# Next scores ahead of the last turned group in two attention stages, and half of the masks added by VectorE

### Which function is being tuned?

```python
x = x + _L0_attn_ref(ln(x), ...)                # stage 0: one head, causal
x = x + _L0_xattn_ref(ln(x), ctx, mask, ...)    # stage 1: 16 heads, mask from the input
x = x + _L0_ffn_ref(ln(x), ...)                 # stage 2: feed-forward in blocks, 4 of 16 kept
x = x + _L1_attn_ref(ln(x), ...)                # stage 3: 16 heads, no mask
x = x + _L1_xattn_ref(ln(x), ctx, tokens, ...)  # stage 4: 16 heads, rotary, mask from tokens
x = x + _L1_ffn_ref(ln(x), ...)                 # experts, 2 of 8 and a shared one

# stage 1; stages 3 and 4 have the same core
scores = einsum('bqhd,bkhd->bhqk', qh, kh) / sqrt(16)
scores = where(mask[:, None], -1e7, scores)
out = einsum('bhqk,bkhd->bqhd', softmax(scores), vh)
```

### What was edited?

In stages 1 and 3 (`overtaken`), the scores of a half go on TensorE ahead of the turn of the last group of the half before; the product with the values follows behind the projection that stood after it. VectorE copies that last group out behind its first maxima, and ScalarE copies the third group in place of the fourth. Not included is the last half of each of the two stages. Of the four mask matmuls in a half, TensorE drops two in stage 1 and one in stage 4; there VectorE adds the mask to the scores in the bank, ahead of the maxima of these groups. In stage 1 the normalisation of a later unit's input (two operations a unit) goes from VectorE to GpSimd. All arithmetic results keep their places.

```diff
-        ACT_TURNS = {1: (3, 7), 3: (3, 7), 4: (1, 3, 5, 7)}
+        ACT_TURNS = {1: (2, 6), 3: (2, 6), 4: (1, 3, 5, 7)}
+        DVE_MASKED = {1: (2, 3, 6, 7), 3: (), 4: (3, 7)}
...
+        def overtaken(U, j):
+            return stage(U) in (1, 3) and (U % PAIRS, j) != (PAIRS - 1, 1)
...
# TensorE: scores
-                    if masks is not None:
+                    added = masks is not None and n not in DVE_MASKED[f]
+                    if added:
                         mm(bank[b][:, :], idnb[:], masks[:, 2 * p + j:2 * p + j + 1, :].to_broadcast([P, 4, S]),
                            start=True, stop=False, skip_group_check=True)
...
-                                  kM[U % 2][strip, c, j, :, :], start=masks is None, stop=True,
+                                  kM[U % 2][strip, c, j, :, :], start=not added, stop=True,
...
# TensorE: half
                     scores(U, j)
...
-                if attends(Z):
+                if overtaken(Z, k):
+                    turn_probs(Z, 4 * k + 3)
+                elif attends(Z):
                     probs_times_values(Z, k)
...
                 (part0, part2)[j](U)
+                if overtaken(Z, k):
+                    probs_times_values(Z, k)
                 if f in ATT:
                     turn_probs(U, 4 * j)
...
-                if attends(U):
+                if attends(U) and not overtaken(U, 0):
                     turn_probs(U, 3)
...
# VectorE
+            def add_mask(U, n):
+                f, p = U // PAIRS, U % PAIRS
+                b, k = spot["s", U, n]
+                dve.wait_ge(filled[b], k)
+                side = {1: mb0, 4: mb1}[f][:, 2 * p + n // 4, :]
+                v.tensor_tensor(four(b), four(b), over(side, 4), ALU.add).then_inc(masked_done, 1)
...
                     for n in range(4 * j, 4 * j + 4):
-                        maxima(U, n)
+                        if n not in DVE_MASKED[f]:
+                            maxima(U, n)
+                        if n == 4 * j and overtaken(Z, k):
+                            copy_probs(Z, 4 * k + 3)
+                    for n in range(4 * j, 4 * j + 4):
+                        if n in DVE_MASKED[f]:
+                            add_mask(U, n)
+                    for n in range(4 * j, 4 * j + 4):
+                        if n in DVE_MASKED[f]:
+                            maxima(U, n)
...
-                if stage(U + 2) in (0, 1, 2, 3) and stage(U) != 0:
+                if stage(U + 2) in (0, 1, 2, 3) and stage(U) not in (0, 1):
                     x_norm(U + 2)
...
# ScalarE: exps, then half
+                if n % 4 == 3 and overtaken(*earlier(U, n // 4)):
+                    Z, k = earlier(U, n // 4)
+                    act.wait_ge(*full("pT", Z, 4 * k + 3))
...
-                if attends(Z):
+                if attends(Z) and not overtaken(Z, k):
                     copy_out(oT[k][:], "O", Z, k)
...
                     (part0, part2)[j](U)
+                if overtaken(Z, k):
+                    copy_out(oT[k][:], "O", Z, k)
...
# GpSimd: part0, with the same x_norm there
                     x_inverse(U + 2)
+                if stage(U) == 1:
+                    x_norm(U + 2)
```

More of the change, by code:

```diff
@@ L249, in program @@
         mx0_done, nmx0_done, sm0_done, ri0_done = sems("mx0_done nmx0_done sm0_done ri0_done")
-        mx_done, ri_done, kM_done = sems("mx_done ri_done kM_done")
+        mx_done, ri_done, kM_done, masked_done = sems("mx_done ri_done kM_done masked_done")
         cst_done, cmv_done, cve_done, crs_done = sems("cst_done cmv_done cve_done crs_done")
@@ L436, in scores @@
                     pe.wait_ge(drained[b], k - 1)
-                    if masks is not None:
+                    added = masks is not None and n not in DVE_MASKED[f]
+                    if added:
                         mm(bank[b][:, :], idnb[:], masks[:, 2 * p + j:2 * p + j + 1, :].to_broadcast([P, 4, S]),
                            start=True, stop=False, skip_group_check=True)
-                    sides.append((b, slice(32 * (n % 4), 32 * (n % 4) + 32)))
+                    sides.append((b, slice(32 * (n % 4), 32 * (n % 4) + 32), added))
                 for c in range(C):
-                    for b, strip in sides:
+                    for b, strip, added in sides:
                         last = mm(bank[b][:, c * T:(c + 1) * T], qT[U % 2][strip, c, j * S:(j + 1) * S],
-                                  kM[U % 2][strip, c, j, :, :], start=masks is None, stop=True,
+                                  kM[U % 2][strip, c, j, :, :], start=not added, stop=True,
                                   skip_group_check=True)
@@ L828, in part3 @@
                     center(3)
-                if attends(U):
+                if attends(U) and not overtaken(U, 1):
                     turn_probs(U, 7)
@@ L974, in residual0, with masked @@
                 last.then_inc(drained[b], 1)
+            def masked(U, n):
+                f, p = U // PAIRS, U % PAIRS
+                here = DVE_MASKED[f]
+                return (f == 4) * PAIRS * len(DVE_MASKED[1]) + p * len(here) + sum(m <= n for m in here)
+            def add_mask(U, n):
+                f, p = U // PAIRS, U % PAIRS
+                b, k = spot["s", U, n]
+                dve.wait_ge(filled[b], k)
+                side = {1: mb0, 4: mb1}[f][:, 2 * p + n // 4, :]
+                v.tensor_tensor(four(b), four(b), over(side, 4), ALU.add).then_inc(masked_done, 1)
             def maxima(U, n):
@@ L979, in maxima @@
                 dve.wait_ge(filled[b], k)
+                if n in DVE_MASKED[U // PAIRS]:
+                    dve.wait_ge(masked_done, masked(U, n))
                 v.tensor_reduce(mx[n % 4][:], four(b), AX.X, ALU.max, negate=True).then_inc(mx_done, 1)
@@ L1246, in half @@
                 f = stage(U)
+                Z, k = earlier(U, j)
                 if f in ATT:
                     for n in range(4 * j, 4 * j + 4):
-                        maxima(U, n)
+                        if n not in DVE_MASKED[f]:
[8 more added lines that the diff above has]
+                            maxima(U, n)
                 elif f == 0 and j == 0:
@@ L1655, in x_inverse, with x_norm @@
                         1.0 + EPS if stage(W) == 4 else None)
+            def x_norm(W):
+                p = W % PAIRS
+                pool.wait_ge(rstd_done, W + 1)
+                pool.wait_ge(*full("c0" if stage(W - 4) == 0 else "xT", W - 4))
+                for j in two:
+                    last = g.tensor_scalar(xn[W % 4][:, j, :], xs(p, j), mv[W % 2][:, j, 0:1], rstd[W % 2][:, j:j + 1],
+                                           ALU.subtract, ALU.mult)
+                last.then_inc(xn_done, 1)
             def masked_keys(W, name, *what):
```

### What did one profiled run look like?

One profiled execution on the slowest core, in us unless ns is written; L12 is line 12 of the kernel. 1 busy time (PEld: TensorE's weight loads), 2 busy tenths in 40 slices (PEclk: granted clock), 3 DMA queues, 4 the chain that ended last, 5 costly groups with the idle time before them and its releaser, 6 DMA issues.

```text
span 807.1 us, 16936 instructions
## 1 busy us (share of the span) xinstructions
PE 771.3 (96%) x6093; PEld 624.1 (77%) x6093; DVE 502.7 (62%) x1386; ACT 422.6 (52%) x1254; POOL 312.7 (39%) x441
## 2 busy tenths in 40 slices
PE   7999999999999999999999999999999989999998
PEld 6887777777788888877777777777777767878876
DVE  4675677677622343147667766677788886566655
ACT  2445677677532223337776766666655676423320
POOL 3232222222233222323222226566678744616550
PEclk9999999999999999999999999999999999999999
DMA  8902233422052236000000003000000001235538
GB/s 315 374 2 73 73 81 112 100 73 74 1 144 73 73 80 138 14 0 2 2 1 2 1 2 118 15 14 15 14 15 28 27 28 39 81 85 166 159 118 312
DMA packets 57569, 61.46 MB, mean 76 GB/s; under 512 B 21296, under 2 KB 48176, under 8 KB 56464
## 3 DMA queue, kind: packets, MB, share of 16 engines
q1 hardware_dynamic: 54080, 51.03, 21.2%
q0 software_dynamic: 3408, 9.34, 3.4%
HBM read 31.10 MB, written 29.27 MB: 75 GB/s over the span
## 4 chain that ended last, share of the span: by engine, by line
PE 65%; ACT 11%; DVE 7%; POOL 6%; issue 5%; DMA 2%; another core or an unknown queue 1%; SPq 1%; POOLq 0%; DVEq 0%
PE pj L368 11%; PE pj L361 8%; PE pj L454 8%; PE ov L530 7%; PE sc L517 7%; ACT pr L1461 6%; PE sc L443 6%; POOL routed_y L1721 5%; PE ov L465 4%; PE sc L438 3%; PE pj L355 3%; DVE mx L980 2%; PE ov L368 2%; ACT qT L1468 1%
## 5 line engine op out<-in xcount | busy, mean ns | idle before, releaser
L1461 ACT ACTIVATE pr<-sc,mx 128x128 f32<-128x128 f32 x768 | 214.6, 414 | 84.3 <-DVE mx L980 84.3
L980 DVE TENSOR_REDUCE mx<-sc 128x4 f32<-128x512 f32 x192 | 119.2, 683 | 41.1 <-PE sc L443 41.0
L454 PE MATMUL pj<-idn,pr 128*128 128x128 f32 x768 | 120.5, 281 | 15.2 <-ACT pr L1461 10.7
L454 PEld LDWEIGHTS pj<-idn,pr 128*128 128x128 f32 x768 | 88.1, 143 | 42.6 <-issue 20.0
L987 DVE COPY pT<-pj 128x512 f32<-128x512 f32 x128 | 87.3, 686 | 38.0 <-PE pj L454 37.4
L1647 POOL TENSOR_SCALAR ve<-mv 128x2 f32<-128x2 f32 x40 | 14.1, 351 | 191.0 <-DVE mv L926 190.0
L1479 ACT ACTIVATE hT<-sc,vecs 128x256 f32<-128x256 f32 x64 | 30.4, 474 | 90.6 <-PE sc L517 90.6
L517 PE MATMUL sc<-xnT,W 128*128 128x256 f32 x256 | 64.1, 380 | 0.0
L530 PE MATMUL ov<-W,hT 128*128 128x256 f32 x256 | 60.5, 381 | 0.0
L1663 POOL TENSOR_SCALAR kM<-kraw,vecs 128x256 f32<-128x256 f32 x64 | 34.8, 558 | 62.5 <-ACT kraw L1447 62.5
L443 PE MATMUL sc<-kM,qT 32*128 32x256 f32 x768 | 55.0, 400 | 0.2 <-ACT hT L1479 0.2
(11 more groups left out here) (225 smaller groups left out, 1522.9 us busy)
## 6 DMA issues: line engine op xcount, KB each, us to landing
sorted_x<-more_xT SPq DMA_DIRECT2D x15, 1152.0 KB, 7.6
kM<-sorted_x SPq DMA_DIRECT2D x39, 129.0 KB
cT<-in_ctxT SPq DMA_DIRECT2D x16, 256.0 KB, 3.4
W<-in_w SPq DMA_DIRECT2D x2, 1024.0 KB, 12.8
cT<-in_ctx SPq DMA_DIRECT2D x8, 256.0 KB, 3.0
W<-in_w_gu SPq DMA_DIRECT2D x1, 2048.0 KB, 9.0
hT<-routed_y SPq DMA_DIRECT2D x8, 256.0 KB, 6.0
out_x<-X SPq DMA_DIRECT2D x8, 256.0 KB, 4.0
```

Source lines behind the costliest of these rows:

```text
L454: last = tr(bank[b][:, i * S:(i + 1) * S], pr[n % 4][:, i, :], idn[:])
L980: v.tensor_reduce(mx[n % 4][:], four(b), AX.X, ALU.max, negate=True).then_inc(mx_done, 1)
L1461: last = a(pr[n % 4][:, i, :], bank[b][:, i * S:(i + 1) * S], ACT.Exp, bias=mx[n % 4][:, i:i + 1])
```

### What were the times without the change?

| | |
|---|---|
| time, median of 3 | 805.96 us (805.84 to 806.11) |
| profiled execution | 808.89 us, span of its records 807.1 us |
| TensorE (PE) matmuls busy | 771.3 us, 96% of the span |
| TensorE weight loads (PEld) busy | 624.1 us, 77% |
| VectorE (DVE) busy | 502.7 us, 62% |
| ScalarE (ACT) busy | 422.6 us, 52% |
| GpSimd (POOL) busy | 312.7 us, 39% |
| granted TensorE clock, mean | 0.994 of full speed |

### What did the forecast say?

The prediction took TensorE to bound the kernel where the change acts. Stage 1 (8 us), stage 3 (2 us) and stage 4 (3 us) sum to 13 us, giving 793 us, between 787 and 801.

### What happened to the run time?

New time over old: 0.9862, so faster.

The change makes the kernel faster by 1.4%: 793.83 us (median of 4, 792.86 to 796.95) against 805.9 us, a ratio of 0.9862 with a 95% interval of 0.9835 to 0.9888, so small but clear of the scatter. The profiled execution took 796.95 us, its records 795.1 us.

A forecast was written before the change was run, and what follows sets the result against it.

The forecast's parts named there:

- TensorE bounds these stages: Stages 1, 3 and 4: TensorE is busy 19.28, 19.13 and 19.65 of 20 us, VectorE and ScalarE 13 to 14.5.
- work taken from TensorE comes off the time: Stages 1, 3 and 4: what TensorE sheds shortens the time, as long as no other engine's loop becomes longer than its work.
- Two masks less on TensorE: Stage 1: four masks take 1.03 us of TensorE; dropping two saves about 0.45 us in each of 16 halves, 7 us.
- the check of VectorE by its busy time: Stage 1: VectorE's 6.2 us in a 9 us half plus 1.4 for two adds makes 7.6, less the normalisation; fits barely.
- The order takes off half of stage 1's idle time: Stage 1: scores ahead of the last turn shorten the loop between exponentials by about 1 us, saving 2 us of idle time.
- One us given back to VectorE in stage 1: Stage 1: VectorE's two adds a half fit barely in the short half, so 1 us is taken off the gain.
- Stage 1 was forecast to give 8 us: Stage 1: 7 us from masks and 2 from the order, less 1 for VectorE, gives 8 us.
- Stage 3 gives 2 us: Stage 3, without masks: idle time is 0.87 in 20 us, 6 us in all; the new order takes off 2.
- One mask a half less in stage 4: Stage 4: one mask, 0.23 us, comes off a full TensorE 16 times, 3 us.
- The way to the other side: Stage 1: VectorE's adds and late copy delay all scores 1 us a half, costing 16 us, about 812 us; slower 0.08.

### Why was the prediction right in the sum and wrong in several of its terms?

The forecast was 793 us, the time 793.83 us. That TensorE bounds these stages, and that filling its waits brings time, held. That work taken from TensorE comes off the time held only in part: with the masks alone moved, TensorE had 48 mask matmuls less, some 10.6 us at 0.22 us each, and the kernel took 801.4 us instead of 805.04, 3.6 us less. The main cause of the gain is the order. With the new order and every mask still on TensorE the kernel took 796.98 us, 8.1 us less (by the interval, 6.0 to 9.9; for the masks, 1.9 to 6.0). The copies that the order exchanges between VectorE and ScalarE are part of these 8.1 us, and the normalisation on GpSimd, worth about 1 us in the change, is in both numbers.

- *Two masks less on TensorE, 0.45 us in each of 16 halves of stage 1, 7 us.* It held in one half of two. With the masks alone moved, the halves with the key and query projections went from 9.73 to 9.29 us; those with the value projection went up from 8.25 to 8.40 us. There VectorE's two adds (1.29 us) stand ahead of its copy of the values out of a PSUM bank, and TensorE needs that bank again for the turn of the attention's output: in the change it waits 0.60 us for it. With one add less in those halves the wait was 0.21 us and the half 7.92 instead of 8.31 us, and the two halves of a unit together about 0.3 us shorter, though TensorE had one mask more to do in them. The step that failed is the check of VectorE by its busy time (6.2 us in a half of 9 us, 1.4 more makes 7.6, which "fits, but barely in the short half"): a half has room for the adds as a sum, but not at the place where they stand, in front of a copy on which TensorE depends.
- *The order takes off half of stage 1's idle time, 2 us.* It was mis-sized. With the order alone the two halves of a middle unit lost 0.56 and 0.08 us, which would be about 5 us in eight units. The whole stage with the passage to the next lost 4.8 us in the traces, 3.6 without the estimated 1.2 us of low clock in the trace before. Three of the four mask matmuls now run while ScalarE finishes the last exponentials, which the estimate by idle time did not see: work, not idle time, moved into the wait.
- *One us given back to VectorE in stage 1.* Within the stage it was about this: 0.14 us in each second half between the order alone and the change. But about another 1 us was lost where stage 1 passes to the next, which the forecast had not counted: from the last scores of stage 1 to the first of stage 3 it took 143.33 us before and 144.43 with the masks alone moved, both at full clock around this seam. There VectorE has the adds, a late copy, and the next stage's router in one row, and TensorE waits 1.83 us in one piece. Timeline of the kernel after, at this seam:

```profile
201.06 1.29 DVE L998 TENSOR_TENSOR sc<-sc,mb 128x512 f32<-128x512 f32 x2
...
204.45 0.42 DVE L1087 TENSOR_TENSOR bias<-pj,rws 128x256 f32<-128x256 f32 x1
...
204.93 1.12 PE L480 MATMUL pj<-idn,oT 128*128 128x128 f32 x4 [1.83 <-DVE bias L1087]
```

  Stage 1 was forecast to give 8 us; in the traces it gave 7.0 from its first to its last scores, and 4.6 with the seam, or about 5.8 and 4.1 with the estimated cost of the lower clock taken out of both traces.
- *Stage 3 gives 2 us.* It gave 4.5. The idle time of a window was the wrong measure here. Most of it, 3.3 us, came from the five middle halves with the value projection, 9.85 to 9.19 us: the last turn of the half before moved to a place where TensorE had been waiting for ScalarE's copy of the turned heads, so the turn cost nothing there. The rest came from the ends of the stage, 0.2 us of it a mask ahead of the first scores of stage 4. The other middle halves stayed at 8.86 and 8.84 us, since from the query projection on ScalarE sets them: query projection, two scaled copies, the last exponentials, then the scores, in this order before and after, with 0.47 us of waiting on TensorE either way.
- *One mask a half less in stage 4, 3 us.* It gave 2.0 (and 0.23 us 16 times is 3.7, not 3). A mask is worth 0.21 us in most halves, but only 0.08 in the first halves of the late units, since there again VectorE's added work delays a copy for which TensorE waits (0.43 us before, 0.56 after).
- *The way to the other side: VectorE's adds delay the last exponentials and with them all scores by 1 us a half, 812 us.* The adds did cost time, but not on this path. In a second half of stage 1 the last two groups of exponentials start 5.03 us behind the scores in the change and 5.04 us with the order alone and no adds. What comes late is the copy of the values, and the half is 0.14 us longer, a seventh of the 1 us. (16 us lost against 8 saved would also give 814 us and not 812.)

The errors had both signs: by the traces about 3.4 us too much for stage 1 with its seam and 1 us too much for stage 4, about 2.5 us too little for stage 3. Another 0.8 us came from the start and the end of the program, which differ between these kernels by more than that. That the sum came within 1 us of the time is thus partly luck. The shares of the stages are differences of two single traces, each with a stretch of 4 us at a mean granted clock of 0.59 (before) and 0.58 (after) near the seam; the two experiments without it, the order alone and the masks alone, carry the argument.

### What carries over to other kernels?

Before work is moved to an engine that has time, look up which results of that engine the bounding engine waits for behind the new work; the room has to be at that place, and a sum of busy times does not show it. A turn or a mask is worth most if it can stand where the bounding engine waits for another engine: put independent work in front of the wait, and look for which halves the wait is merely moved. Where the program goes from one stage to the next, count the added work again, as other work is queued there.

### What did the runs show of the hardware?

The normalisation is two VectorE operations on 256 elements a partition in SBUF. They take 0.73 us together where GpSimd is idle, 1.21 to 1.38 us in six of the eight units of stage 1 of the kernel before, and 1.68 us with the normalisation put back, both beside a GpSimd add of 1.27 to 1.30 us: VectorE's pair ends shortly after GpSimd's add in each case, as if it had stood still for most of it. The Trainium skill, page "SBUF — State Buffer", section "SBUF: two separate sides", calls the port pair that the two engines share an exclusive lock, where the second comer blocks until the first has finished; these times agree with it, though no run here shows the lock itself. On GpSimd the same two operations take 2.44 us, so a busy time is not carried over from one engine to another.

The add of a bf16 mask from SBUF to fp32 scores in PSUM took 0.69 us for 512 elements, as long as the add of the values' fp32 bias, and two in a row 1.29 us. The Trainium skill, page "VectorE: DVE Perf Modes", section "The perf-mode tier table", puts an add of two tensors with one in PSUM in the slowest tier whatever the type; the trace agrees, with 0.69 us for both. On TensorE a mask is a bf16 matmul of 512 columns that added 0.22 us to a row of masks, a third of VectorE's time.
